# Re-pipelining the conv stage of a conv + mixture-of-experts kernel

### Which function is being tuned?

```python
# x: (64 batches, 64 channels, 1024); 3 experts, 2 used per batch
h = conv1d(x, weight, K=9, pad=4, groups=4) + (c @ c_weight.T)[:, :, None] + bias[None, :, None]
vision_len = int(64 * 0.3)                       # 19 of the 64 rows of each batch
text   = mean(abs(h[:, vision_len:, :]))         # per batch
vision = mean(abs(h[:, :vision_len, :]))         # per batch
router_input = concatenate([h, text / (vision + 1e-8)], axis=-1)
scores = softmax(router_input @ gate_w + gate_b)
top_val, top_idx = top_k(scores, 2);  top_val /= sum(top_val) + 1e-8
# the first row of a batch picks its two experts j; weights stay per row
expert_j(h) = act_j(h @ w1[j] + b1[j]) @ w2[j] + b2[j]      # tanh, gelu, silu
out = x + sum_i top_val[..., i] * expert_{top_idx[:, 0, i]}(h)
```

### What was edited?

- The first group is chosen from 16 batches instead of 24; the early routing is spread over other steps of the conv stage, and the loads of the first group (h and four weight units) are issued in step 12 instead of step 10.
- `x_raw` has three buffers instead of two, and its rows in DRAM are laid out so that two batches are contiguous in a partition.
- The gate matmuls run two steps behind the convolution, with two buffers for the split h.
- The sum of |h| over the text rows goes from VectorE to ScalarE, as four activations a step, one a batch, that accumulate; that over the vision rows stays on VectorE and goes to the head of the step.
- The copies of x: four in the conv stage (steps 3, 5, 7, 9 instead of 3, 6, 9, 12), seven in the first group instead of twelve, five in the second. The zero fills (six of h_park, six of the output) go from the first group to the steps 2 to 7 of the conv stage. The three loads of b2 are issued in units 5, 7 and 9 of the first group instead of together in unit 4.
- The h split of the first group goes into the steps 14 to 16 on GpSimd and one step ahead on ScalarE.

```diff
-EARLY = 24
+EARLY = 16
+XR = 3
...
-            x_raw = cb("x_raw", [P, 2, 4 * XW])
+            x_raw = cb("x_raw", [P, XR, 4 * XW])
...
-        CONV_COPIES = (3, 6, 9, 12)
+        CONV_COPIES = (3, 5, 7, 9)
+        H_QUADS = (QUADS - 2, QUADS - 1, QUADS)
+        FIRST_COPIES, SECOND_COPIES = (4, 6, 8, 10, 12, 13, 14), (0, 2, 4, 6, 7)
+        B2_LOADS = (5, 7, 9)
...
-                    sp.dma_start(x_raw[:, q % 2, 2 * XW * a:2 * XW * (a + 1)].rearrange("p (b n) -> p b n", b=2),
-                                 xs[4 * q + 2 * a:4 * q + 2 * a + 2].rearrange("b p n -> p b n")).then_inc(x_in[(2 * q + a) % 4], 16)
+                    sp.dma_start(x_raw[:, q % XR, 2 * XW * a:2 * XW * (a + 1)], xs[2 * q + a]).then_inc(x_in[(2 * q + a) % (2 * XR)], 16)
...
+            def clear_spare(i):
+
+                sp.dma_start(h_park[B + i], zeros[:, :]).then_inc(spare_rows, 16)
+                i, a = i // 2, i % 2
+                sp.dma_start(out[B + 2 * i:B + 2 * i + 2, :, 512 * a:512 * (a + 1)].rearrange("b c l -> (b c) l"),
+                             zeros[:, :]).then_inc(spare_rows, 16)
+
             load_x(0)
             load_x(1)
+            load_x(2)
             for q in range(QUADS):
-                if 1 <= q < QUADS - 1:
+                if 1 <= q < QUADS - 2:
                     sp.wait_ge(x_lo_done, 2 * q)
-                    load_x(q + 1)
+                    load_x(q + 2)
+                if q == EARLY_Q + 3:
+                    load_logits(EARLY)
                 if q >= 1:
                     store_h(q - 1)
-                if q >= 2:
-                    store_logits(q - 2)
-                if q == EARLY_Q + 1:
-                    load_logits(EARLY)
+                if q >= 3:
+                    store_logits(q - 3)
                 if q in CONV_COPIES:
                     copy_x(CONV_COPIES.index(q))
-                if q == EARLY_Q + 4:
+                if 2 <= q < 2 + SLOTS:
+                    if q == 2:
+                        sp.wait_ge(zeros_done, 1)
+                    clear_spare(q - 2)
+                if q == EARLY_Q + 8:
                     sp.wait_ge(early_routed, 2)
...
+            def strength(q):
+
+                act.wait_ge(ht_done, CONV_GROUPS * (q + 1))
+                for i in range(4):
+                    if i >= 2:
+                        act.wait_ge(abs_done, 4 * q + i - 1)
+                    elif q:
+                        act.wait_ge(abs_done, 4 * (q - 1) + i + 3)
+                    act.activation(junk[i % 2], ht[:, q % 2, KC * i:KC * (i + 1), VIS:C], ACT.Abs,
+                                   accum_out=stat[:, 4 * q + i, 1:2]).then_inc(abs_done, 1)
...
             for q in range(QUADS + 1):
-                if q >= 2:
-                    keep_logits(q - 2)
                 if q < QUADS - 1:
                     for a in range(2):
                         split_x(q + 1, a)
+                if q >= 3:
+                    keep_logits(q - 3)
                 if q >= 1:
                     for a in range(2):
                         split_ht(q - 1, a)
-                if q in (QUADS - 2, QUADS - 1):
-                    for s in range(3):
-                        split_h(0, 3 * (q - QUADS + 2) + s)
+                if q + 1 in H_QUADS:
+                    for s in range(2):
+                        split_h(0, 2 * H_QUADS.index(q + 1) + s)
...
+                if q >= 1:
+                    strength(q - 1)
...
             for q in range(QUADS + 1):
-                if q == EARLY_Q + 3:
-                    early_pairs()
-                if q == EARLY_Q + 4:
-                    early_table()
+                if q >= 1:
+                    strength(q - 1)
                 for a in range(2):
                     if q < QUADS:
                         turn(q, a)
                     if q >= 1:
                         split_ht(q - 1, a)
-                for a in range(2):
-                    if q < QUADS:
+                if q < QUADS:
+                    for a in range(2):
                         turn(q, 2 + a)
-                    if q >= 1:
-                        strength(q - 1, a)
-                if q == EARLY_Q + 1:
+                if q == EARLY_Q + 3:
                     dve.wait_ge(fold_mm, 1)
...
                     choose(bank[6], EARLY)
+                if q == EARLY_Q + 5:
+                    early_pairs()
+                if q == EARLY_Q + 7:
+                    early_table()
...
-                if q >= 1:
-                    gates(q - 1)
+                if q >= 2:
+                    gates(q - 2)
+            gates(QUADS - 2)
...
-    xs = pad.reshape(B, CONV_GROUPS, CG, BLOCKS + 1, 8).transpose(0, 2, 4, 1, 3).reshape(B, P, XW)
+    xs = pad.reshape(2 * QUADS, 2, CONV_GROUPS, CG, BLOCKS + 1, 8).transpose(0, 3, 5, 1, 2, 4).reshape(2 * QUADS, P, 2 * XW)
```

More of the change, by code:

```diff
@@ L130, in build @@
             ht = cb("ht", [P, 2, 4 * KC, C])
-            hg_hi = cb("hg_hi", [P, 4 * KC, C], f32r)
-            hg_lo = cb("hg_lo", [P, 4 * KC, C], f32r)
+            hg_hi_odd = cb("hg_hi_odd", [P, 4 * KC, C], f32r)
+            hg_lo_odd = cb("hg_lo_odd", [P, 4 * KC, C], f32r)
             t_hi = cb("t_hi", [P, 2 * CONV_GROUPS, P], f32r)
@@ L135, in build @@
             shift = cb("shift", [P, CONV_GROUPS, P], f32r)
+        junk = [route[:, at:at + KC * (C - VIS)].rearrange("p (k c) -> p k c", c=C - VIS) for at in (2100, 2480)]
+        hg_hi_even, hg_lo_even = (t[:, 2:4, :].rearrange("p r (k c) -> p (r k) c", c=C) for t in (w_hi, w_lo))
+        hg_hi, hg_lo = (hg_hi_even, hg_hi_odd[:, :, :]), (hg_lo_even, hg_lo_odd[:, :, :])
         zz = sb("zz", [P, 2, N])
@@ L151, in build @@
         t_hi_done, t_lo_done, ctx_mm, shift_done, gate_done = sem("t_hi_done"), sem("t_lo_done"), sem("ctx_mm"), sem("shift_done"), sem("gate_done")
-        x_in = [sem(f"x_in{i}") for i in range(4)]
+        x_in = [sem(f"x_in{i}") for i in range(2 * XR)]
         x_copied = sem("x_copied")
         x_hi_done, x_lo_done, conv_mm, ht_done, stat_done = sem("x_hi_done"), sem("x_lo_done"), sem("conv_mm"), sem("ht_done"), sem("stat_done")
+        abs_done = sem("abs_done")
         hg_hi_done, hg_lo_done, gate_mm, logits_done = sem("hg_hi_done"), sem("hg_lo_done"), sem("gate_mm"), sem("logits_done")
@@ L243, in _ @@
             store_h(QUADS - 1)
+            store_logits(QUADS - 3)
             store_logits(QUADS - 2)
@@ L254, in store_acc, with group @@
                                  acc[C * (s % 2):C * (s % 2) + C, s // 2, cols]).then_inc(acc_out, 16)
-            def group(g, first=False, last=False):
+            def group(g, first=False, second=False, last=False):
                 e = sp.value_load(table[0:1, ds(g + NSLOT, 1)], min_val=0, max_val=E - 1)
@@ L266, in group @@
                         load_logits(B)
[L267 to L277, removed]
-                            for a in range(2):
[L279 to L282, removed]
+                    if first and u in B2_LOADS:
+                        i = B2_LOADS.index(u)
+                        if i == 0:
+                            for par in range(2):
+                                sp.wait_ge(h_out[par], 16 * (QUADS // 2))
+                            sp.wait_ge(stat_done, QUADS)
+                            sp.wait_ge(abs_done, 4 * QUADS)
+                        sp.dma_start(b2_all[:, i, :], b2[i:i + 1, :].to_broadcast([P, D])).then_inc(s_b2, 16)
+                    if first and u in FIRST_COPIES:
+                        copy_x(len(CONV_COPIES) + FIRST_COPIES.index(u))
+                    if second and u in SECOND_COPIES:
+                        copy_x(len(CONV_COPIES) + len(FIRST_COPIES) + SECOND_COPIES.index(u))
                     if u == (15 if first else 6) and not last:
@@ L298, in _ @@
             group(0, first=True)
-            with sp.Fori(1, SIXES - 1) as g:
+            group(1, second=True)
+            with sp.Fori(2, SIXES - 1) as g:
                 group(g)
@@ L333, in split_x @@
                 pool.wait_ge(x_hi_done, 2 * q + a + 1)
-                pool.tensor_tensor(x_lo[:, q % 2, half], x_raw[:, q % 2, half], x_hi[:, q % 2, half].bitcast(f32), ALU.subtract).then_inc(x_lo_done, 1)
+                pool.tensor_tensor(x_lo[:, q % 2, half], x_raw[:, q % XR, half], x_hi[:, q % 2, half].bitcast(f32), ALU.subtract).then_inc(x_lo_done, 1)
             for a in range(2):
@@ L358, in _ @@
             pool.iota(steps[:, :], [[SLOTS, MOST]], base=0, channel_multiplier=0, **kw).then_inc(consts, 1)
-            for q in range(1, QUADS):
-                for a in range(2):
-                    split_x(q, a)
             def split_h(s):
@@ L399, in group @@
                         pool.tensor_tensor(h_lo[:, s, :], h_raw[:, s, :], h_hi[:, s, :].bitcast(f32), ALU.subtract).then_inc(h_lo_done, 1)
-            for s in range(SLOTS):
-                split_h(s)
+            for q in range(1, QUADS + 1):
+                if q < QUADS:
+                    for a in range(2):
```

(64 more changed lines are left out.)

### What did one profiled run look like?

How to read it: one execution, slowest core, us unless ns; L and a number is a source line. 1 busy time by engine, 2 the same in 40 slices (tenths; PEclk the granted TensorE clock), 3 DMA queues, 4 the chain that set the end, 5 groups by cost and what they waited for, 6 DMA issues and landing times.

```text
span 1719.3 us, 27356 instructions
## 1 busy us (share of the span) xinstructions
PE 1637.6 (95%) x8320; PEld 1450.9 (84%) x8320; DVE 1246.9 (73%) x1689; ACT 952.5 (55%) x1359; POOL 184.2 (11%) x129
## 2 busy tenths in 40 slices
PE   6886868999999999999999999999999999999998
PEld 4664666988989989989889889899899898898887
DVE  6895748967668668668677676686686686776886
ACT  3432443755646647557557556466475575564664
POOL 5553532000000000000000000000000000000000
PEclk9998979999999999999999999999999999999999
DMA  6757597756656657557567566566576575675875
GB/s 199 246 206 267 192 349 239 215 176 201 205 182 208 196 183 219 177 188 232 166 193 224 167 203 202 186 207 195 183 220 175 187 233 166 192 218 171 259 236 168
DMA packets 115074, 353.82 MB, mean 206 GB/s; under 512 B 14716, under 2 KB 14940, under 8 KB 114780
## 3 DMA queue, kind: packets, MB, share of 16 engines
q1 hardware_dynamic: 113996, 352.48, 65.8%
q10 hardware_dynamic: 1040, 0.88, 0.2%
HBM read 298.68 MB, written 71.40 MB: 215 GB/s over the span
## 4 chain that ended last, share of the span: by engine, by line
PE 84%; DVE 6%; DMA 3%; SPq 3%; ACT 2%; issue 2%; POOL 0%; DVEq 0%; ACTq 0%
PE bank L997 42%; PE bank L985 40%; DVE hg_lo L568 3%; DMA w_raw<-in_w_dram 2%; PE bank L914 2%; DMA x_raw<-in_xs_dram 1%; ACT x_hi L429 1%; PE bank L898 1%; SPq L217 1%; ACT hg_hi L437 1%; DVE ht L562 1%; SPq L186 0%; DVE w_lo L795 0%; SPq L194 0%; SPq L279 0%
## 5 line engine op out<-in xcount | busy, mean ns | idle before, releaser
L455 ACT ACTIVATE w_hi<-w_raw 128x1024 fp32r<-128x1024 f32 x368 | 390.3, 1062 | 427.3 <-PE bank L997 364.9
L795 DVE TENSOR_TENSOR w_lo<-w_raw,w_hi 128x1024 fp32r<-128x1024 f32 x360 | 439.2, 1221 | 205.9 <-ACT w_hi L455 205.3
L985 PE MATMUL bank<-h_hi,w_hi 128*128 128x384 f32 (+1 forms) x1472 | 486.5, 331 | 16.9 <-ACT ge L492 14.7
L985 PE MATMUL bank<-h_lo,w_hi 128*128 128x384 f32 (+1 forms) x1472 | 485.5, 330 | 0.0
L985 PE MATMUL bank<-h_hi,w_lo 128*128 128x384 f32 (+1 forms) x1472 | 485.4, 330 | 0.0
L997 PE MATMUL bank<-w_hi,act_hi 128*128 128x512 f32 x1056 | 418.4, 396 | 1.0 <-DVE w_lo L795 1.0
L997 PE MATMUL bank<-w_hi,act_lo 128*128 128x512 f32 x1056 | 417.6, 395 | 0.0
L997 PE MATMUL bank<-w_lo,act_hi 128*128 128x512 f32 x1056 | 417.6, 395 | 0.0
L985 PEld LDWEIGHTS bank<-h_hi,w_hi 128*128 128x128 f32 x1472 | 279.8, 190 | 19.5 <-issue 16.0
L985 PEld LDWEIGHTS bank<-h_lo,w_hi 128*128 128x128 f32 x1472 | 280.0, 190 | 1.0
L985 PEld LDWEIGHTS bank<-h_hi,w_lo 128*128 128x128 f32 x1472 | 279.9, 190 | 0.0
(11 more groups left out here) (172 smaller groups left out, 1204.3 us busy)
## 6 DMA issues: line engine op xcount, KB each, us to landing
w_raw<-in_w_dram SPq DMA_DIRECT2D x368, 512.0 KB, 4.1
h_raw<-h_park SPq DMA_DIRECT2D x132, 256.0 KB, 3.1
out_dram<-acc SPq DMA_DIRECT2D x128, 256.0 KB, 2.9
acc<-out_dram SPq DMA_DIRECT2D x126, 256.0 KB, 3.8
x_raw<-in_xs_dram SPq DMA_DIRECT2D x32, 516.0 KB, 7.0
h_park<-ht SPq DMA_DIRECT2D x16, 1024.0 KB, 4.9
b_all<-in_b_dram SPq DMA_DIRECT2D x3, 512.0 KB, 5.4
h_park<-zeros SPq DMA_DIRECT2D x6, 256.0 KB, 11.8
```

Source lines behind the costliest of these rows:

```text
L455: act.activation(w_hi[:, r, :], w_raw[:, r, :], ACT.Copy).then_inc(w_hi_done, 1)
L795: dve.tensor_tensor(w_lo[:, r, :], w_raw[:, r, :], w_hi[:, r, :].bitcast(f32), ALU.subtract).then_inc(w_lo_done, 1)
L985: last = pe.matmul(bank[L1_BANK + u % 2][:, 0:size(g) * C], a[:, w, k * P:(k + 1) * P], b[:, 0:size(g), k * C:(k + 1) * C], start=(k + i = ...
```

### What were the times without the change?

| | us |
|---|---|
| median of 3 runs | 1719.84 |
| profiled execution, its own time | 1720.8 |
| profiled execution, span | 1719.3 |
| PE busy | 1637.6 (95%) |
| DVE busy | 1246.9 (73%) |
| ACT busy | 952.5 (55%) |
| POOL busy | 184.2 (11%) |

### What did the forecast say?

The prediction took VectorE's in-order work to bound the conv stage's step; 20 us from the steps, 6 from the hole and 14 from the first group made 40 us, likeliest 1,680 us, range 1,662 to 1,702.

### Did it help?

New time over old: 0.9659, so faster.

The changed kernel takes 1660.82 us (median of 4 runs, 1660.32 to 1662.37), against 1719.94 us for the kernel before, now of 4 runs: a ratio of 0.9659, 95% interval 0.9644 to 0.9674. That is 59 us less, where 40 us less had been forecast; the range began at 1,662 us. The profiled execution took 1660.52 us, with a span of 1658.8 us.

A forecast was written before the change was run, and what follows sets the result against it.

The forecast's parts named there:

- VectorE, in order, sets it.: Conv stage: VectorE's in-order work, not TensorE, sets the 10.34 us step; moving its 1.606 us text sum gives about 20 us.
- 9.0 us for the new step: Conv stage: step falls to the larger of VectorE's 8.75 and TensorE's 8.6 us, taken as 9.0 us for GpSimd's disturbance.
- GpSimd disturbing VectorE: Conv stage: GpSimd's splits keep disturbing VectorE, so the step is taken as 9.0 us rather than 8.75 us.
- The hole in the conv stage: Where the first group's loads are issued, x lands late; x three deep and later loads return 6 us.
- The first group, 14 us: First group: fewer copies, no zero fills and spread b2 loads return about 12 us of weight waits, plus a little clock.
- a little: First group: the clock's share of the gain, given no figure, beside about 12 us from shorter waits.
- the routing chain: First group: VectorE's routing, hidden by the holes before, takes back part of the gain; no size given.
- Seven instead of twelve copies: First group: fewer copies, with no zero fills and spread b2 loads, should return about 12 us.
- The way to end slower: Conv steps 2 to 9: fills and copies make x late, sums delay the split; steps 11 us, time 1,730 us; slower 0.05.
- ScalarE's four sums: Conv stage: four dependent Abs sums, estimated at 2 to 3 us a step, might hold up the next split.

### Why was the prediction right or wrong?

The direction was right, the size wrong: 59 us were gained where 40 were forecast, and the time fell just below the range of 1,662 to 1,702 us. The main cause of the outcome is that the conv stage's 10.36 us step was a loop through three engines, which the gates two steps behind cut, together with the copy of the logits put behind the splits of x: the step fell to 8.4 us. With both put back and all else as changed, the step is at 10.36 us again and the kernel takes 24.7 us longer. With it go a third buffer for x, without which the shorter step is lost to late loads (26.2 us longer with two), and the copies, zero fills and b2 loads spread out and taken out of the first group (24.7 us longer with them put back). Each was undone alone, and they overlap: the sum of all, with 10.1 us for the sums of |h|, is 86 us, more than the gain.

**The step that failed: "VectorE, in order, sets it."** The prediction took VectorE's work for the bound, the text sum of 1.6 us for what would be won from it, and 9.0 us for the new step; it named the gates two steps behind but gave them no term. Its 8.75 us for VectorE is about the old step less the sum (10.34 less 1.606 gives 8.73), as if VectorE had no idle time. Over five steps VectorE was busy for 45.78 of 51.79 us before, and for 37.68 of 42.15 us after, 7.5 us a step. Moved to ScalarE alone, in the kernel before, the sums brought 2.9 us in all, and the step stayed at 10.36 us.

TensorE waited for VectorE's hg_lo (the low part of the split h), which was true; but hg_lo waited for ScalarE's split of h, this for the split of x and the copy of the logits, and that copy for the gate matmuls themselves. Because the sums ran beside the loop, taking them away didn't shorten the step. The new step is 8.4 us, which is TensorE's own work (busy for 42.15 of those 42.15 us): it had been read as about 8.6 us from its idle time, and should have been taken as the goal once nothing in the loop held it. About 1.97 us a step over 15 steps is 30 us, not 20. VectorE's order counts only behind the loop: in the changed kernel with the text sums put back on it, VectorE was busy for 15.00 of 15 us from 60 to 75 us, and the kernel took 10.1 us longer.

The Trainium skill's page Perfetto Trace Analysis, section Identifying the Most-Contended Engine, says to optimize the engine with the highest occupancy first. Here VectorE was that engine in the conv stage (busy for 13.80 of 15 us from 60 to 75 us, TensorE's matmuls for 11.38 and its weight loads for 8.38), and relieving it alone gave 0.16%; the measurement decides against that rule for this stage as it stood. The same page, section Optimization Strategy, says to find the gaps of the engine in question and what releases them. Followed through one whole step of this trace, that leads from TensorE's gap before the gate matmuls back to the gate matmuls, 10.36 us earlier.

**GpSimd disturbing VectorE, the reason for taking 9.0 us:** the disturbance is real, and before the change it lay on the loop, because VectorE's two hg_lo do. In the kernel before (start us, us, what):

```profile
68.02 1.65 DVE L568 TENSOR_TENSOR hg_lo<-ht,hg_hi 128x1024 fp32r<-128x1024 f32 x1 [0.91 <-ACT hg_hi L437]
...
70.22 2.78 DVE L568 TENSOR_TENSOR hg_lo<-ht,hg_hi 128x1024 fp32r<-128x1024 f32 x1
...
104.14 1.18 DVE L568 TENSOR_TENSOR hg_lo<-ht,hg_hi 128x1024 fp32r<-128x1024 f32 x1
```

GpSimd made x_lo, the low part of x, from 66.16 to 71.92 us, beside the first two; from 102.02 to 112.13 us, beside the third, it was idle. So the pair of a step took 2.07 us longer than twice 1.18 us. Without that the loop would have taken about 8.3 us (an estimate, 10.36 less 2.07), no more than TensorE's own 8.4 us; no run took the disturbance out alone, so whether that would have done as much as the cut stays open. In the changed kernel one hg_lo of a step still took 2.97 us (at 57.28 us, where the trace calls it w_lo) and the other 1.18 us (at 60.81 us), and TensorE didn't wait: 9.0 us failed because hg_lo no longer held up the gates, not because the disturbance ended. The Trainium skill's page SBUF — State Buffer, section Who interferes with whom, says that a VectorE instruction with two SBUF inputs contends with a GpSimd instruction that reads SBUF; the trace agrees, with 1.18 us alone and 1.65 and 2.78 us beside x_lo.

**The hole in the conv stage, where the first group's loads are issued, 6 us:** somewhat more came back. The two gate matmuls around it were 12.9 us farther apart than a normal step before, and 4.6 us after: 8.3 us. The early routing on VectorE, which had not been priced, also costs less: the gate matmuls around it were 4.6 us farther apart than two normal steps before (93.76 to 119.03 us), and 1.8 us farther than four after (78.39 to 113.77 us).

**The first group, 14 us:** right in the main mechanism, small in size. It gave 19.6 us; with copies, fills and b2 loads put back together the group grew by 23.5 us, so the crowded queue accounts for all of it. TensorE's wait for ScalarE's gelu (ge) fell by 11.5 us, where about 12 were forecast. The clock was the term that was too small: it was granted at 0.92 of full speed over the group instead of 0.86, and TensorE's busy time fell from 84.24 to 78.66 us, 5.6 us where "a little" had been put down. And the prediction expected the routing chain to take part of the gain back; it didn't: TensorE's two longest waits for routing went from 6.1 and 2.3 us to 2.7 and 3.0 us.

"Seven instead of twelve copies" is not what TensorE met, though. SyncE runs ahead, and between TensorE's first matmul of the first group and its first of the second, eleven copies were issued (169 to 243 us), against twelve before (197 to 247 us). What went away in this time are the twelve fills of 256 KB and the four copies at the group's very start, behind which a load of weights took 14.51 us to land. The median load of weights in the group landed in 8.9 us instead of 11.9.

**The way to end slower, x late behind fills and copies:** the mechanism exists, but the third buffer of x takes it up. From 45 to 60 us the DMA engines were busy for 0.98 of the time, and TensorE lost nothing there. With two buffers ScalarE waited 57 us for x; but even that kernel took 1687.04 us, far from the 1,730 us feared. ScalarE's four sums, feared as a hold-up, take 2.0 us a step and fit.

### What carries over to other kernels?

A wait names the last link, not the bound: follow the chain for one whole period, and if it comes back to the instruction it began with, only what lies on that loop, or cutting it, changes the period; work that lies beside the loop is free as long as it fits into its engine's idle time. When a period gets shorter, look at once for the next limit, here a load issued in program order behind stores, and give it a buffer before it binds. A part that is worth little alone can be worth more after another (the sums: 3 us with the loop, 10 us without it), so parts of a re-pipelining are judged together.

### What did the runs show of the hardware?

TensorE's granted clock fell with its gaps here. In the hole before, 135 to 150 us, TensorE was busy for 2.68 of 15 us and the granted clock averaged 0.76 of the full 2.4 GHz there and 0.78 in the next 15 us, part of the time at 1.2 GHz; after, it was busy for 12.18 of the corresponding 15 us, and the clock stood at 0.89 and then at 1.00. Over the whole run the mean rose from 0.984 to 0.994, and TensorE's busy time fell from 1637.6 to 1627.4 us for the same 8320 matmuls.

VectorE's subtraction of two 128x1024 operands took 1.18 us while GpSimd was idle, and 1.65 and 2.78 us beside GpSimd's subtractions. Four activations with an accumulated sum on ScalarE, 490 ns each, started 0.49 us apart, although the trace lists a read of 186 ns behind each.
